# Scaling the third attention head's one-hot columns on ScalarE instead of VectorE

## The diff under test

VectorE scales R for heads 1 and 2 alone. ScalarE scales it for head 3, in six activations a tile, with the coefficient column as the scale. They stand in its step after `distances` and ahead of the GRU's activations. TensorE's weighted sums and VectorE's next use of an R buffer wait for them as well, and the coefficient product signals a semaphore of its own.

```diff
@@ one_hot(t), VectorE
                 dve.wait_ge(s_s0, t - 3)
+                dve.wait_ge(s_third, t - 3)
@@ coefficients(t, part), VectorE
                 ch.wait()
-                ch.mark(dve.tensor_tensor(coef[:, b, :], pe3[:, b, :], vr[:, b, :], ALU.mult))
+                if t >= 2:
+                    dve.wait_ge(s_third, t - 1)
+                dve.tensor_tensor(coef[:, b, :], pe3[:, b, :], vr[:, b, :], ALU.mult).then_inc(s_co, 1)
             elif part == 4:
                 if t >= 3:
                     dve.wait_ge(s_sup, t - 2)
-                ch.wait()
-                shape = [P, SIDE, HEADS, HALF]
+                dve.wait_ge(s_co, t + 1)
+                two = HEADS - 1
+                shape = [P, SIDE, two, HALF]
                 for side in range(2):
                     first = side * SIDE
                     last = dve.tensor_tensor(
-                        S[:, t % 3, first:first + SIDE, HALF:K4 * HALF].rearrange("p v (k i) -> p v k i", i=HALF),
+                        S[:, t % 3, first:first + SIDE, HALF:(K4 - 1) * HALF].rearrange("p v (k i) -> p v k i", i=HALF),
                         spread(R[:, t % 4, first:first + SIDE, :], 2, shape),
-                        spread(edges_of(coef, b)[:, chunk_of(first):chunk_of(first) + SIDE, :], 3, shape), ALU.mult)
+                        spread(edges_of(coef, b)[:, chunk_of(first):chunk_of(first) + SIDE, 0:two], 3, shape), ALU.mult)
                 last.then_inc(s_cf, 1)
@@ ScalarE
+        def third_head(t):
+            act.wait_ge(s_co, t + 1)
+            for v in range(WINDOWS):
+                at = chunk_of(v) * HEADS + HEADS - 1
+                last = act.activation(S[:, t % 3, v, (K4 - 1) * HALF:K4 * HALF], R[:, t % 4, v, :], ACT.Copy,
+                                      scale=coef[:, t % 2, at:at + 1])
+            last.then_inc(s_third, 1)
@@ step(t), ScalarE
             if t < NT - 1:
                 distances(t + 1)
+            if 1 <= t <= NT:
+                third_head(t - 1)
             for k, o in stages(t, 13, 4, 3, 2, 1, 0):
@@ weighted_sums(t), TensorE
             pe.wait_ge(s_cf, t + 1)
+            pe.wait_ge(s_third, t + 1)
             pe.wait_ge(s_s0, t + 1)
```

More of the change, by code:

```diff
@@ L1526, in second_layer @@
     names = ("s_hot", "s_eo", "s_l", "s_lgt", "s_p", "s_pn", "s_me", "s_mr", "s_le", "s_pe", "s_cf", "s_s0", "s_sup",
-             "s_supc", "s_dist", "s_near", "s_stored", "s_ch4")
+             "s_supc", "s_dist", "s_near", "s_stored", "s_ch4", "s_co", "s_third")
     (s_hot, s_eo, s_l, s_lgt, s_p, s_pn, s_me, s_mr, s_le, s_pe, s_cf, s_s0, s_sup,
-     s_supc, s_dist, s_near, s_stored, s_ch) = (sem(n + "3", ctx) for n in names)
+     s_supc, s_dist, s_near, s_stored, s_ch, s_co, s_third) = (sem(n + "3", ctx) for n in names)
     names = ("s_ns", "s_nsc", "s_r", "s_z", "s_in", "s_hn", "s_gr", "s_gz", "s_hnb", "s_na", "s_nn", "s_nt", "s_ee",
```

## What the kernel has to compute

```python
def _gat_head(h, node_adj, edge_adj, W, a):
    hW = h @ W
    hp = (node_adj > 0).astype(hW.dtype) @ hW
    hm = (node_adj < 0).astype(hW.dtype) @ hW
    e_plus = leaky_relu(concatenate([hp, hm], axis=1) @ a, ALPHA)[:, 0]
    e_minus = leaky_relu(concatenate([hm, hp], axis=1) @ a, ALPHA)[:, 0]
    att = where(edge_adj > 0, e_plus[None, :], NEG_INF)
    att = where(edge_adj < 0, e_minus[None, :], att)
    att = softmax(att, axis=1)
    return att * edge_adj @ hW
...
node_support = node_adj_norm @ h
edge_output = _gru_cell(node_support, h, edge_Wih, edge_Whh, edge_bih, edge_bhh)
edge_support = sum over the 3 heads of _gat_head(...) / 3
node_output = _gru_cell(edge_support, h, node_Wih, node_Whh, node_bih, node_bhh)
return de[:, None] * edge_output + dn[:, None] * node_output
```

## The kernel as it stood

| | before |
|---|---|
| time, median of 3 runs | 738.72 us (737.27 to 744.03) |
| profiled execution, its own time | 739.85 us |
| span of the profiled execution | 736.9 us |
| PE (TensorE) busy | 532.6 us, 72% |
| DVE (VectorE) busy | 627.1 us, 85% |
| ACT (ScalarE) busy | 498.7 us, 68% |
| POOL (GpSimd) busy | 487.7 us, 66% |
| VectorE's scaling products (L1705), 64 | 45.4 us, mean 750 ns |
| ScalarE's scaling by the edge value (L1932), 192 | 48.8 us, mean 332 ns |

### Profiler output for the unedited kernel

How to read it: one execution, slowest core, us unless ns; L and a number is a source line. 1 busy time by engine, 2 the same in 40 slices (tenths; PEclk the granted TensorE clock), 3 DMA queues, 4 the chain that set the end, 5 groups by cost and what they waited for, 6 DMA issues and landing times. The chain is left out here.

```text
span 736.9 us, 13469 instructions
## 1 busy us (share of the span) xinstructions
PE 532.6 (72%) x3703; PEld 412.6 (56%) x3703; DVE 627.1 (85%) x1712; ACT 498.7 (68%) x1117; POOL 487.7 (66%) x698
## 2 busy tenths in 40 slices
PE   5657575858685657584756683158899999999980
PEld 5556464747575646574746542147666666566650
DVE  3899999899999999999999914267789999999954
ACT  2687988887988898977888611045566566576643
POOL 2058888777878788878888711777777777774000
PEclk9756777585768787668687796579999999999995
DMA  8965666565757566657575401332332332331001
GB/s 291 199 240 187 228 199 220 177 241 164 254 162 258 170 248 200 220 175 243 168 251 158 102 16 8 62 67 54 67 66 48 66 70 47 79 77 30 23 14 52
DMA packets 52515, 103.19 MB, mean 140 GB/s; under 512 B 16083, under 2 KB 43238, under 8 KB 48358
## 3 DMA queue, kind: packets, MB, share of 16 engines
q1 hardware_dynamic: 42214, 81.12, 33.1%
q0 software_dynamic: 10240, 21.32, 14.5%
HBM read 96.05 MB, written 6.36 MB: 139 GB/s over the span
## 5 line engine op out<-in xcount | busy, mean ns | idle before, releaser
L1595 POOL DMA_INDIRECT maskT<-node_table,idx_all x160 | 163.3, 1021 | 70.5 <-issue 47.1
L520 POOL DMA_INDIRECT G<-messages,idx x160 | 158.9, 993 | 75.7 <-DVE idx L667 40.7
L758 ACT ACTIVATE maskT<-psT 128x1024 bf16 (+1 forms) x128 | 130.5, 1019 | 45.3 <-PE psT L900 45.3
L900 PE MATMUL psT<-identb,sg 128*128 128x128 bf16 x1024 | 97.2, 253 | 83.8 <-ACT sg L751 81.6
L602 DVE FIND_INDEX8 pos<-pay,A 128x8 uint32<-128x1024 f32 x128 | 154.9, 1215 | 0.0
L751 ACT ACTIVATE sg<-A 128x1024 bf16<-128x1024 f32 x128 | 134.9, 1054 | 7.6 <-issue 4.4
L900 PEld LDWEIGHTS psT<-identb,sg 128*128 128x128 bf16 x1024 | 76.6, 115 | 105.0 <-ACT sg L751 93.7
L499 POOL TENSOR_SCALAR S<-iota,rec_all,wt 128x64 f32<-128x64 f32 x180 | 101.8, 575 | 0.0
L2050 PE MATMUL psS<-maskT 128*128 128x256 f32 x384 | 92.8, 392 | 0.5
L2050 PEld LDWEIGHTS psS<-maskT 128*128 128x128 f32 x384 | 71.9, 193 | 12.6 <-issue 2.5
L933 PE MATMUL psY<-G,S 128*64 128x129 f32 x384 | 64.4, 426 | 0.0
(11 more groups left out here) (221 smaller groups left out, 1226.9 us busy)
## 6 DMA issues: line engine op xcount, KB each, us to landing
A<-in_adj SPq DMA_DIRECT2D x32, 2048.0 KB
G<-messages,idx POOLq DMA_INDIRECT x160
maskT<-node_table,idx_all POOLq DMA_INDIRECT x160, 2.7
messages<-maskT SPq DMA_DIRECT2D x8, 258.0 KB, 10.2
mt<-messages SPq DMA_DIRECT2D x32, 64.5 KB
maskT<-in_x SPq DMA_DIRECT2D x8, 256.0 KB, 5.1
node_table<-hrow SPq DMA_DIRECT2D x32, 64.0 KB
A<-node_table SPq DMA_DIRECT2D x7, 256.0 KB
```

The source lines that it names most:

```text
L520: pool.indirect_dma_start(G[:, b, c, :], None, msg_d[:, :], bass.IndirectOffsetOnAxis(ap=idx[:, b, c:c + 1], axis=0))\
L758: act.activation(m["maskT"][:, 8 * g:8 * g + 8, bass.ds(t * P, P)], psT[:, g % 2, :].rearrange("p (j i) -> p j i", i=P), ACT.Copy, scale=f ...
L900: last = pe.transpose(psT[:, g % 2, j * P:(j + 1) * P], sg[:, g % 2, j * P:(j + 1) * P], m["identb"][:, :])
L1595: pool.indirect_dma_start(G[:, t % GB, c, :], None, padded_d[:, :], bass.IndirectOffsetOnAxis(ap=e["idx"][:, t, c:c + 1], axis=0))\
```

## On the chip

Change in run time: +1.3%.

| | before | after |
|---|---|---|
| time, median | 740.42 us (737.27 to 744.03, 4 runs) | 750.0 us (748.67 to 753.3, 4 runs) |
| ratio | | 1.0132, 95% interval 1.0096 to 1.0168 |
| profiled execution, its own time | 739.85 us | 753.3 us |

The change made the kernel 9.6 us slower. Of the three outcomes with chances, "slower by over 1%" (0.45) came.

The account below looks back on a forecast made before the run. TensorE was taken to bound the kernel, VectorE following closely. 738.7 us plus 7.7 us for seven full batches gave 746 us, 8 in 10 between 737 and 753.

Parts of the forecast that it names:

- slower by over 1%: Outcome for the whole kernel's time, chance 0.45, beside within 1% at 0.46 and faster by over 1% at 0.09.
- TensorE sets the pace, so VectorE's 13 us bring nothing: Steady stretch, second layer: TensorE busy 49.99 of 50 us, so sparing VectorE 0.41 us a tile, 13 us over 32, shortens nothing.
- The sizes: Per tile: two scaling products fall from 750 to 544 ns each; six added ScalarE activations take 1.53 us as they overlap.
- VectorE's candidate waits about 1.2 us for late gates in a batch's third step: Third step of each batch: from-state activation ends 1.53 us later, at 579.31; VectorE, in order, waits 1.2 us.
- The split has no slack, so TensorE stands still for 1.1 us: Same step: split ends at 582.53, TensorE's to-edges loads start at 582.59, so TensorE stands still about 1.1 us.
- A like wait one step earlier adds up to 0.4 us: Step before a batch's third: may add up to 0.4 us a batch; VectorE's 0.41 us may take off as much.
- Seven batches of 1.1 us: Whole layer: TensorE's standstill of about 1.1 us recurs in seven full batches, giving +7.7 us.

## Afterwards

### Why the forecast was right, and where its steps were not

The main cause of the 9.6 us is the place of the third head's six activations in ScalarE's program order. They take 1.43 us of ScalarE's time ahead of the gate activations, the next softmax Exp and the copy of the weighted sums, and two engines wait for these. With the same activations moved behind that copy, the kernel took 743.56 us against 740.85 before (ratio 1.0026, interval 0.9994 to 1.0057), and 16 steady tiles (13 to 29, between the layer's start and its tail) took 112.74 us, against 112.30 before and 119.16 after the change. Adding the activations in their place without relieving VectorE cost 13.4 us (754.21 us).

Three terms are used below. To-edges is TensorE's product that carries each row's softmax maximum and inverse sum back to its edges. The split is the work by which VectorE prepares what it multiplies. The candidate is the part of the GRU that VectorE computes from ScalarE's gates.

- **TensorE sets the pace, so VectorE's 13 us bring nothing: right in the main.** With VectorE's cut alone the kernel took 742.58 us (ratio 0.9994, interval 0.9953 to 1.0035), and 16 tiles gained 1.0 us of the 6.4 that VectorE was spared. Where ScalarE has made VectorE late the same cut brought 2.1 us in 16 tiles (121.30 to 119.16).
- **The sizes: right.** A product went from 750 to 548 ns (forecast: 544), and the six activations span 1.53 us.
- **VectorE's candidate waits about 1.2 us for late gates in a batch's third step: right in kind, too small.** It waited 1.54 to 1.80 us in the steady batches. A wait for the new state, up to 1.2 us in another step of the batch, was not foreseen.
- **The split has no slack, so TensorE stands still for 1.1 us: the path was right, the size too small, and a second path was missing.** In one batch the candidate started 1.83 us late, the split ended 1.75 us late and to-edges started 1.76 us late. It is more than 1.2 as, by the trace, the wait one step earlier had already made VectorE late, and ScalarE's step with it (its coefficient Exp started 0.68 us later than before, counted from to-edges). The missing path is the copy of the sums out of the one PSUM buffer. It stands behind the gates on ScalarE and was late too: the weighted sum waited 1.49 us for it, and the split held to-edges for only 0.28 us more. With the third head behind the gates but still ahead of the copy this wait stayed (0.70 to 1.10 us a batch in the steady stretch), and 16 tiles took 115.12 us. So freeing the gates brought back 4.0 of the 6.9 us lost in 16 tiles, and freeing the Exp and the copy as well brought 2.4 more. As the two waits overlap, the shares hold for this order.
- **A like wait one step earlier adds up to 0.4 us: too small.** From the second to the third step's to-edges product it took 7.46 us (630.74 to 638.20), against 6.75 in the batch before the change (625.78 to 632.53), 0.7 more. With the 1.76 of the step after (8.20 against 6.44) that is the batch's 2.47.
- **Seven batches of 1.1 us: both factors were off, and they nearly cancelled.** The two full batches up to tile 17 lost 0.5 us together, then came 1.9, 2.5 and 2.4 us, and 1.5 for the last two tiles. Until 545 us the chain of waits of the changed kernel ran mostly through GpSimd's gathers, and VectorE was then ahead of TensorE: before the to-edges product at 579.52 us the split had ended 1.75 us early. One step later the lead was used up (the split ended at 585.74 us, and to-edges started at 585.80). From then on every batch paid. That the lead explains the free batches is read from the trace and was not tried.

That the forecast time of 746 us came near was in part luck: a cost too small by half was counted for twice as many batches as paid in full.

### What to carry to other kernels

An engine with a third of its time free has room for work only where it idles. Before moving work to it, list what stands behind the new place in its program order and who waits for each of those instructions, the copies that free a single buffer included. Here the same six activations cost 9.6 us ahead of the gates, and behind the copy 2.7 us in the medians (743.56 against 740.85, with no loss inside the interval) and 0.4 us in 16 steady tiles. The new place delays the moved work itself too: TensorE waited 4.4 us for it near the layer's start.

Relief for an engine that was busy for 47.4 of 50 us brought 1.0 us of the 6.4 that it was spared in 16 tiles, as TensorE was full. The chain of waits ran through the relieved engine and did not show this; only the run with the relief alone did.

### What the runs showed of the hardware

The first to-edges product, ahead of which all six kernels do the same work, started 5.8 us apart in the six traces (470.39 to 476.17 us), and the kernel before varied from 737.49 to 745.4 us on one chip. So differences of 0.2% to 0.5% had to be read from a stretch of the trace and not from the total.
